# A four-layer graph network on one core: second-layer gathers with two slots, edge-network jobs spread over ScalarE's chunk steps, and gate scaling on VectorE

## The chip, the core and the metric

The kernel runs on one core of a Trainium2 chip. The core has TensorE (matmuls; its weight loads are a row of their own in the profile), VectorE, ScalarE and GpSimd, and SyncE, which here only issues DMAs. In the profile they are PE and PEld, DVE, ACT, POOL and SP. The metric is the device time of one execution in microseconds; lower is better.

## What is computed

12,500 nodes with 48 features each, 400,000 edges sorted by `dst`, and four layers, each closed by a residual and a normalization over the features:

```python
x = _layernorm(x + L0(x, edge_index, edge_attr_32, W1, b1, W2, b2))   # relu MLP of (x[dst], x[src], edge), summed by dst
x = _layernorm(x + L1(x, src, dst, W, b))                             # x[src] summed by dst, normalized by degrees, relu(h @ W.T + b)
x = _layernorm(x + L2(x, edge_index, W, b))                           # norm * x[dst] summed by src, relu(agg @ W.T + b)
x = _layernorm(x + L3(x, edge_index, edge_attr_40, edge_weight, node_type, node_vec, ...))
```

The last layer has an edge network, which doesn't depend on x:

```python
gate = silu(edge_attr @ W1.T + b1) @ W2.T + b2
gate = gate + adapt_logit                              # one number per edge
cw   = where(distances < CUTOFF, 0.5 * (cos(pi * distances / CUTOFF) + 1.0), 0.0)
msg  = gate * h[dst] * (cw * mj)[:, None]
agg  = segment_sum(msg, src, num_segments=N)
```

In the kernel's form the gate of an edge is `gate * cw + adapt_logit * cw`: one product and one sum with a number per edge, called `cwg` and `cwa`.

## The kernel before

Edges lie in tiles of 128 (one edge per partition), 25 tiles to a group (`GT`), 125 groups (`NG`). A group is cut in five chunks of five tiles (`NCH`, `CT`). Each layer is a pass over the 125 groups, followed by an epilogue over the nodes. Every engine has its own program, a loop over groups (`Fori`), and they meet only in semaphores: `wait_ge` waits for a count, `then_inc` raises it when an instruction or a DMA is complete. An engine works in its program's order, and so does each DMA queue.

**First layer** (`pass0`): not touched by the change.

**Second layer** (`pass1`, from L959). Of a group's 25 tiles, 15 (`ST`) get their source rows by an indirect DMA of GpSimd each (L1079), into the single buffer `rows`, after SyncE has loaded their ids into `sd` (L1041, three DMAs, one for each chunk of five tiles). Both wait for `row_free`, which TensorE raises when it has used the chunk's rows of the group before. SyncE first loads all ids of the group (L1035). VectorE's group begins with register loads (numbers of bodies and windows, and tile starts, L1149 to L1151), then three casts of the ids (L1158 to L1160) and key comparisons (L1172). TensorE builds adjacency counts (L1293), multiplies them with the node table (L1312), and at the end of a group sums the gathered rows (L1338). ScalarE copies the counts (L1066) and writes zeros to the message buffer in memory.

**Third and fourth layer** (`scatter_pass`, from L1543, called with layer 2 and layer 3; `gated` is true in the last). For each group SyncE loads the edges' ids (L1661), five windows of the node table (L1667) and, last, the group's per-edge data: `esr` in the third layer; distances and the stored gates `gin` in the fourth. VectorE makes one-hots (L1792), TensorE looks up the rows with them (L1897) in PSUM banks `look[c]`, and the messages `msg` are made from these: by a copy of ScalarE in the third layer (L1986), and by VectorE's product with `gate` in the fourth (`take`, L1801). ScalarE also puts the row's place (`uring`, L1988) and clears the bank after it is taken (L1992). GpSimd then scatters each of the 25 tiles with an indirect DMA (L1727) into a buffer in memory sorted by `src`. From group 40 on (`READ0`) the groups are "reading": sorted messages of earlier groups come back (SyncE), VectorE makes one-hots of 128x1280 (L1758), TensorE sums the blocks (L1863), VectorE adds them up (L1770).

In the first 40 groups of both these layers stand the **jobs**: the edge network's work for the last layer. One job covers one group's edges in five items. An item is: features loaded (SyncE, `load_features`, L1685), a hidden product (TensorE, L1870), a silu (ScalarE, L1949), the gates' products (TensorE, L1877), a copy from PSUM (ScalarE, L1956) and a store of the gates to memory, which ScalarE issues (L1959). `GATES2 = (39, 0, 0)` and `GATES3 = (8, 31, 78)`: the third layer has 39 groups with a double job (ten items), the fourth 8 with a double and 31 with a single one (five items).

The order around the change is written out by hand. TensorE does `look_up(g)` and then `jobs(g - 1)`. SyncE does `load_edges(g)` and then `load_features(g)`, whose DMAs wait item by item for the hidden products of the job before, since `eat` has one slot. ScalarE does, in `group(g)`: in the fourth layer 25 scalings that make `gate` from `gin` (L1976), each with a scale and a bias per partition; then `begin(c)` for the chunks, and `clear_look(c - 1)` after each; then, fourth layer, `cut_weights(g + 1)`; then all items of `jobs(g)`. `begin(c)` waits until the scatters of that chunk of the group before have landed, and `clear_look(c)` until VectorE has taken the chunk:

```python
                begin(0)
                for c in range(1, NCH):
                    begin(c)
                    clear_look(c - 1)
                clear_look(NCH - 1)
                if gated and many >= 0:
                    cut_weights(g + 1)
                if many > 0:
                    jobs(g, many)
```

Of the kernel before, what the change touches and what calls it, by code (L numbers as in the profile page):

```python
# [98 lines left out]
def bc(ap, shape):  # L99
    return ap.to_broadcast(shape)  # L100
# [837 lines left out]
def load_bodies(eng, who, pl, r, g):  # L938
# [4 lines left out]
    eng.load(regs, r["meta1"][0:1, ds(g, 1), DT:DT + 3])  # L943
# [10 lines left out]
def pass1(nc, pl, a, d, r, ps):  # L954
# [21 lines left out]
    with Stage(nc, "l1") as s:  # L976
        ids = s.sb("ids", [P, 2, GT, 2], I32)
        sd = s.sb("sd", [P, ST, 2], I32)
        rows = s.sb("rows", [P, ST, F])
# [38 lines left out]
        sd_in, gat = ([s.sem(f"{k}{c}") for c in range(SC)] for k in ("sd_in", "gat"))  # L1018
# [51 lines left out]
        @block.gpsimd  # L1070
        def _(pool):
            with pool.Fori(0, NG) as g:
                _bodies, before, _last = load_bodies(pool, "pool", pl, r, g)
                for c in range(SC):
                    pool.wait_ge(sd_in[c], (g + 1) * 16)
                    pool.wait_ge(row_free, before * SC + c + 1)
                    pool.nop(nofuse=True)
                    for t in range(c * CT, (c + 1) * CT):
                        pool.indirect_dma_start(rows[:, t, :], None, d["y1"], bass.IndirectOffsetOnAxis(  # L1079
                            ap=sd[:, t, 0:1], axis=0)).then_inc(gat[c], 16)  # L1080

        @block.vector
        def _(dve):
# [64 lines left out]
            def group(g, part):  # L1148
                starts32, rounds, _before, _last = load_group(dve, "dve", pl, r, g)  # L1149
                bodies, before, _last = load_bodies(dve, "dve", pl, r, g)  # L1150
                dve.load(starts, r["meta1"][0:1, ds(g, 1), 0:DT])  # L1151
                dve.reg_mov(step, 0)
                dve.reg_alu(left, rounds, WN, ALU.mult)
                dve.reg_alu(left, left, -WN, ALU.add)
# [5 lines left out]
                v.tensor_scalar(digits[:, 1, :], mine[:, :, 0], P.bit_length() - 1, None, ALU.arith_shift_right).then_inc(self_id, 1)  # L1160
                dve.wait_ge(self_id, g * 9 + 3)
# [1250 lines left out]
```

## Time and profile before

| | before |
|---|---|
| median of 3 runs (lowest, highest) | 25989.83 us (25975.83, 26004.07) |
| the profiled execution | 25983.92 us |
| its span | 25982.2 us |
| PE busy | 11445.1 us, 44% of the span |
| PEld busy | 9637.4 us, 37% |
| DVE busy | 9725.5 us, 37% |
| ACT busy | 4118.2 us, 16% |
| POOL busy | 11079.1 us, 43% |
| mean granted clock of TensorE | 0.637 of full speed |

The difference between the profiled execution and its span is what lies around the program. Busy time is the time in which an engine works on an instruction; two engines may be busy at once, and a share of the span is a mean over stages that have little in common. The layers lie in the span as follows: first layer to about 6400 us, second from 6489 to about 11400, third from 11501 to about 18700, fourth from 18812 to about 25860; the epilogues lie between and behind.

### The profile page before, as it was taken

How to read it: one execution, taken by the hardware profiler on the slowest of the kernel's cores; microseconds unless marked ns; L12 is line 12 of the kernel's file. 1: busy time of each engine (PE TensorE's matmuls, PEld its weight loads, DVE VectorE, ACT ScalarE, POOL GpSimd, SP SyncE). 2: the span in 40 equal slices, each digit the busy share in tenths (PEclk: the TensorE clock that was granted, in tenths of full speed). 3: DMA queues.
4: the chain of work that ended last, by engine and by line, in shares of the span. 5: the costliest groups of instructions: out<-in, count | busy, mean ns of one | idle time of the engine just before them, and what ended most of it. 6: DMA issues, size and time to landing. Idle time of an engine off the chain costs nothing. (4 is left out here: it accounts for less than half of the span.)

```text
span 25982.2 us, 304731 instructions
## 1 busy us (share of the span) xinstructions
PE 11445.1 (44%) x63600; PEld 9637.4 (37%) x63601; DVE 9725.5 (37%) x26262; ACT 4118.2 (16%) x11323; POOL 11079.1 (43%) x11411
## 2 busy tenths in 40 slices
PE   5555555555555555544444333333532233333334
PEld 5444545445333333332323333333421123333334
DVE  3444444444554444441011343333501123333335
ACT  1000000001111111112221010010132222222221
POOL 3444444444333333333333444444334444444443
PEclk9999999999555555555555555555555555555555
DMA  4222222222111111112222112111221121122121
GB/s 96 64 64 64 64 64 65 65 64 62 31 30 31 30 31 31 32 47 64 62 61 62 53 54 55 53 54 54 52 61 55 54 56 55 55 56 56 55 55 48
DMA packets 1610938, 1406.86 MB, mean 54 GB/s; under 512 B 1018792, under 2 KB 1477691, under 8 KB 1606446
## 3 DMA queue, kind: packets, MB, share of 16 engines
q1 hardware_dynamic: 633320, 636.64, 9.5%
q0 software_dynamic: 410000, 462.80, 7.6%
q10 hardware_dynamic: 567508, 306.27, 4.3%
q8 instruction: 31, 0.51, 0.0%
q14 instruction: 79, 0.65, 0.0%
HBM read 984.46 MB, written 420.15 MB: 54 GB/s over the span
## 5 line engine op out<-in xcount | busy, mean ns | idle before, releaser
L1727 POOL DMA_INDIRECT order<-l_msg,l_uring x6250 | 6066.4, 971 | 7893.9 <-ACT l_uring L1988 6072.3
L1863 PE MATMUL ps<-l_ordb,l_ohs 128*128 128x49 f32 x15040 | 3325.6, 412 | 5000.8 <-DVE acc L1770 2796.4
L1863 PEld LDWEIGHTS ps<-l_ordb,l_ohs 128*128 128x128 f32 x15040 | 3255.8, 331 | 5070.5 <-DVE acc L1770 2887.7
L545 POOL DMA_INDIRECT l_rows<-btab,l_sd x3125 | 2986.9, 956 | 3359.6 <-DMA l_sd<-in_sd 2168.2
L1079 POOL DMA_INDIRECT l_rows<-y,l_sd x1875 | 1820.1, 971 | 3069.0 <-DMA l_sd<-in_sd 2535.7
L1770 DVE TENSOR_TENSOR acc<-acc,ps 128x49 f32 x7520 | 1527.0, 206 | 3982.9 <-DMA btab<-pro_stb 2093.5
L701 PE MATMUL ps<-l_ohe,l_hid 128*128 128x32 f32 x6250 | 1370.1, 366 | 2613.4 <-issue 2613.2
L701 PEld LDWEIGHTS ps<-l_ohe,l_hid 128*128 128x128 f32 x6250 | 1435.4, 323 | 2564.0 <-issue 2563.0
L1870 PE MATMUL ps<-l_eat,l_w 80*96 80x384 f32 x1250 | 980.9, 888 | 1591.1 <-DMA l_rows<-y,l_sd 1343.3
L1293 PE MATMUL ps<-l_okey,l_hlo 128*128 128x294 bf16 x2520 | 760.4, 423 | 2088.5 <-ACT l_adj L1066 697.0
L686 PE MATMUL ps<-l_rhs,l_lhs 64*128 x6250 | 1422.0, 423 | 284.5 <-issue 110.8
L1897 PE MATMUL ps<-l_win,l_oht 96*128 x6250 | 559.6, 241 | 2164.8 <-DVE l_oht L1792 1691.3
L1976 ACT ACTIVATE l_gate<-l_gin,l_cwa,l_cwg 128x48 f32 (+1 forms) x3125 | 1008.2, 413 | 3108.4 <-DVE l_cwa L1784 3021.5
L686 PEld LDWEIGHTS ps<-l_rhs,l_lhs 64*128 64x128 f32 x6250 | 1350.9, 328 | 345.6 <-issue 345.6
L1066 ACT ACTIVATE l_adj<-ps 128x588 f16<-128x588 f32 x1260 | 797.2, 665 | 4047.6 <-issue 2636.1
L731 ACT ACTIVATE l_hid<-l_rows 128x640 f32<-128x640 f32 x625 | 460.4, 737 | 5754.6 <-DVE l_rows L622 5527.1
L1804 DVE TENSOR_TENSOR l_prod<-ps,l_esr 128x160 f32<-128x160 f32 x625 | 202.4, 324 | 2962.5 <-ACT l_uring L1988 1968.1
L1897 PEld LDWEIGHTS ps<-l_win,l_oht 96*128 96x128 bf16 x6250 | 366.9, 123 | 2357.7 <-issue 2357.7
L1312 PEld LDWEIGHTS ps<-l_adj,yhm 128*96 128x96 f16 x12348 | 997.4, 182 | 488.4 <-DVE acc L1146 349.6
L1293 PEld LDWEIGHTS ps<-l_okey,l_hlo 128*128 128x128 bf16 x2520 | 176.4, 108 | 2666.2 <-issue 1379.8
L652 DVE TENSOR_TENSOR acc<-acc,ps 128x32 f32 x625 | 118.1, 189 | 2724.7 <-PEq L705 2648.9
L1758 DVE TENSOR_TENSOR l_ohs<-ps,l_ordb 128x1280 f32<-128x1280 f32 x752 | 1114.0, 1483 | 55.7 <-issue 38.8
(312 smaller groups left out, 15684.1 us busy)
## 6 DMA issues: line engine op xcount, KB each, us to landing
l_ordb<-order SPq DMA_DIRECT2D x752, 250.0 KB
l_dstb<-ids SPq DMA_DIRECT2D x250, 600.0 KB
order<-l_msg,l_uring POOLq DMA_INDIRECT x6250
order<-l_zero ACTq DMA_DIRECT2D x125, 775.0 KB
l_eat<-in_ea40P SPq DMA_DIRECT2D x625, 120.0 KB, 2.1
gates<-l_made ACTq DMA_DIRECT2D x625, 120.0 KB, 1.7
l_gin<-gates SPq DMA_DIRECT2D x125, 600.0 KB
l_rows<-btab,l_sd POOLq DMA_INDIRECT x3125
```

What stands on the lines that cost most here:

```text
L545: pool.indirect_dma_start(rows[:, t, :], None, d["btab"], bass.IndirectOffsetOnAxis(ap=sd[:, t, 0:1], axis=0)).then_inc(gat[c], 16)
L686: last = t.matmul(pre[c % 2][:, j * P:(j + 1) * P], lhs[:, c * CE + j * P:c * CE + (j + 1) * P], window, start=True, stop=True)
L701: last = t.matmul(hacc[:, c, :], hid[:, c * CT + j, :], ohe[:, c * CT + j, :], start=(j == 0), stop=(j == CT - 1))
L1079: pool.indirect_dma_start(rows[:, t, :], None, d["y1"], bass.IndirectOffsetOnAxis(ap=sd[:, t, 0:1], axis=0)).then_inc(gat[c], 16)
L1293: done = t_.matmul(pair[t % 2][:, h, :], hlo[:, t % BUILT, :], okey[:, t % BUILT, h * HB * WD:(h + 1) * HB * WD], start=True, stop=True)
L1312: done = t_.matmul(packed, r["yhm"][:, b, :], adj[:, b, :], start=(b == 0), stop=(b == NB - 1))
L1727: pool.indirect_dma_start(d["order"], bass.IndirectOffsetOnAxis(ap=uring[:, t:t + 1], axis=0), msg[:, t, :], None).then_inc(sc[c], 16)
L1758: v.tensor_tensor(ohs[b][:, :, :], bc(count_row[:, None, :], [P, RB[b], P]), bc(lo, [P, RB[b], P]), ALU.is_equal).then_inc(ohs_ready, 1)
L1770: v.tensor_tensor(cols, cols, red[b % 2][:, k * MW:(k + 1) * MW], ALU.add).then_inc(agg_added, 1)
L1863: done = t.matmul(red[b % 2][:, k * MW:(k + 1) * MW], ohs[b][:, k, :], ordb[b][:, k, 0:MW], start=True, stop=True)
L1870: t.matmul(zps, w1[:, :], eat[:, i // NCH, i % NCH, :], start=True, stop=True).then_inc(z_ready, 1)
L1976: done = nc.scalar.activation(gate[:, t, 0:F], gin[:, ds(g % 2, 1), t, :].rearrange("p o f -> p (o f)"), ACT.Identity, bias=cwa[:, t:t + 1 ...
```

## The change

Second layer. `sd` and `rows` get two slots. SyncE loads a group's `sd` in one DMA, after a new semaphore `group_done` says that TensorE has finished the group two before, and waits until it has landed. GpSimd's gathers wait for that and, from the second group on, for the landing of the same chunk's gathers of the group before; no longer for `row_free`. TensorE's and GpSimd's loops are unrolled by two, so that the slot is a constant. SyncE and GpSimd no longer load the body counts into registers. VectorE does its three casts ahead of the register loads, and two of its three loads become one.

Third and fourth layer. ScalarE's `group(g)` takes the items of `jobs(g - 1)`, a fifth of them after each chunk step: one or two items after `begin(c)` and `clear_look(c - 1)`. The last `clear_look` and `cut_weights` come behind the last items. Group 0 then has no items and the groups 1 to 39 have them. In the first 40 groups of the fourth layer the scaling of gates leaves ScalarE: VectorE does it with one product and one sum over the group, between its one-hots and its takes. The programs of SyncE, TensorE and GpSimd are the same in these layers.

```diff
@@ second layer (pass1) @@
-        sd = s.sb("sd", [P, ST, 2], I32)
-        rows = s.sb("rows", [P, ST, F])
+        sd = s.sb("sd", [P, 2, ST, 2], I32)
+        rows = s.sb("rows", [P, 2, ST, F])
...
-                _bodies, before, _last = load_bodies(sp, "sp", pl, r, g)
...
-                for c in range(SC):
-                    sp.wait_ge(row_free, before * SC + c + 1)
-                    sp.nop(nofuse=True)
-                    sp.dma_start(sd[:, chunk_cols(c), :], a["sd"][:, ds(g * GT + c * CT, CT), :]).then_inc(sd_in[c], 16)
+                sp.wait_ge(group_done, g + 1)
+                sp.nop(nofuse=True)
+                sp.dma_start(sd[:, ds(g % 2, 1), :, :].rearrange("p o t k -> p (o t) k"), a["sd"][:, ds(g * GT, ST), :]).then_inc(sd_in, 16)
+                sp.wait_ge(sd_in, (g + 1) * 16)
+                sp.nop(nofuse=True)
...
-            with pool.Fori(0, NG) as g:
-                _bodies, before, _last = load_bodies(pool, "pool", pl, r, g)
+            def gather(g, slot, behind):
+                pool.wait_ge(sd_in, (g + 1) * 16)
+                pool.nop(nofuse=True)
                 for c in range(SC):
-                    pool.wait_ge(sd_in[c], (g + 1) * 16)
-                    pool.wait_ge(row_free, before * SC + c + 1)
-                    pool.nop(nofuse=True)
+                    if behind:
+                        pool.wait_ge(gat[c], g * (16 * CT))
+                        pool.nop(nofuse=True)
                     for t in range(c * CT, (c + 1) * CT):
...
+            with pool.Fori(0, 1) as g:
+                gather(g, 0, False)
+            with pool.Fori(0, NG // 2) as h:
+                gather(2 * h + 1, 1, True)
+                gather(2 * h + 2, 0, True)
...
             def group(g, part):
-                starts32, rounds, _before, _last = load_group(dve, "dve", pl, r, g)
-                bodies, before, _last = load_bodies(dve, "dve", pl, r, g)
-                dve.load(starts, r["meta1"][0:1, ds(g, 1), 0:DT])
...
                 v.tensor_scalar(digits[:, 1, :], mine[:, :, 0], P.bit_length() - 1, None, ALU.arith_shift_right).then_inc(self_id, 1)
+                starts32, rounds, _before, _last = load_group(dve, "dve", pl, r, g)
+                bodies, before, _last = load_bodies(dve, "dve", pl, r, g, starts)
...
+                pe.sem_inc(group_done, 1)
@@ third and fourth layer (scatter_pass) @@
+                if gated and not reading:
+                    dve.wait_ge(edge_in, (g + 1) * EDGE)
+                    dve.wait_ge(coef_ready, g + 1)
+                    v.tensor_tensor(gate[:, :, 0:F], gin[:, ds(g % 2, 1), :, :].rearrange("p o t f -> p (o t) f"),
+                                    bc(cwg[:, :].rearrange("p (t o) -> p t o", o=1), [P, GT, F]), ALU.mult).then_inc(self_gate, 1)
+                    dve.wait_ge(self_gate, g + 1)
+                    v.tensor_tensor(gate[:, :, 0:F], gate[:, :, 0:F], bc(cwa[:, :].rearrange("p (t o) -> p t o", o=1), [P, GT, F]), ALU.add).then_inc(gate_ready, NCH)
...
-            def jobs(g, many):
-                silu(g, many, 0)
-                for i in range(many * NCH):
+            def some_jobs(g, many, c):
+                if many and c == 0:
+                    silu(g, many, 0)
+                for i in range(c * many, (c + 1) * many):
                     if i + 1 < many * NCH:
                         silu(g, many, i + 1)
                     copy_made(g, many, i)
...
-                if gated:
+                if gated and reading:
                     act.wait_ge(edge_in, (g + 1) * EDGE)
                     act.wait_ge(coef_ready, g + 1)
                     for c in range(NCH):
                         make_gates(c)
                 begin(0)
+                some_jobs(g - 1, many, 0)
                 for c in range(1, NCH):
                     begin(c)
                     clear_look(c - 1)
+                    some_jobs(g - 1, many, c)
                 clear_look(NCH - 1)
-                if gated and many >= 0:
+                if gated and not end:
                     cut_weights(g + 1)
-                if many > 0:
-                    jobs(g, many)
...
             for begin, end, many in spans:
-                with act.Fori(max(begin, 1), end) as g:
-                    group(g, False, many)
+                with act.Fori(begin + 1, end + 1) as g:
+                    group(g, False, False, False, many)
```

## Rows read from the trace of the kernel before

**Rows 1.** Stretches: from:to, length, busy us (instructions) of engines, PEclk, DMA share, GB/s.
```profile
6700.00:11300.00 4600.00, 2350.09 (x18874) 1469.08 (x18874) 2288.61 (x7801) 752.88 (x1190) 1716.69 (x1770) 0.56 0.13 31
11583.22:14074.11 2490.89, 1051.64 (x3885) 728.49 (x3885) 261.81 (x482) 522.65 (x1481) 896.98 (x925) 0.50 0.22 62
14138.83:14170.70 31.87, 1.84 (x25) 1.66 (x25) 7.21 (x15) 5.90 (x25) 24.26 (x26) 0.50 0.20 54
14276.63:18439.39 4162.76, 1635.79 (x8506) 1532.07 (x8505) 1660.16 (x4619) 410.94 (x1620) 1964.06 (x2026) 0.50 0.20 54
18812.12:19376.86 564.74, 225.28 (x840) 154.68 (x840) 51.90 (x113) 179.58 (x511) 194.35 (x200) 0.50 0.22 62
19376.86:21094.00 1717.14, 470.12 (x1950) 310.23 (x1950) 194.70 (x421) 491.04 (x1591) 728.70 (x750) 0.50 0.20 55
21150.82:21185.75 34.93, 1.94 (x25) 1.28 (x25) 6.13 (x13) 12.80 (x39) 24.28 (x26) 0.50 0.13 37
21297.95:25627.74 4329.79, 1600.03 (x8505) 1513.58 (x8505) 1614.36 (x4699) 960.22 (x3483) 1966.89 (x2025) 0.50 0.20 55
```

**Rows 2.** The page's costliest groups: count, busy us, mean ns, idle before, its releaser.
```profile
L1727 POOL DMA_INDIRECT order<-l_msg,l_uring x6250 | 6066.4, 971 | 7893.9 <-ACT l_uring L1988 6072.3
```

**Rows 3.** Time line, job group, third layer: start, us, engine, line [idle before, releaser].
```profile
12712.16 0.37 ACT L1956 ACTIVATE l_made<-ps 128x240 f32<-128x240 f32 x1 [0.63 <-PE ps L1877]
...
12717.17 0.37 ACT L1956 ACTIVATE l_made<-ps 128x240 f32<-128x240 f32 x1 [0.63 <-PE ps L1877]
...
12720.86 0.34 SPq L1661 DMA_DIRECT2D l_dstb<-ids  x1
12721.83 5.29 SPq L1667 DMA_DIRECT2D l_win<-y  x5
12721.84 0.37 ACT L1956 ACTIVATE l_made<-ps 128x240 f32<-128x240 f32 x1 [1.72 <-PE ps L1877]
...
12725.38 0.96 POOL L1727 DMA_INDIRECT order<-l_msg,l_uring  x1 [35.64 <-ACT l_uring L1988]
...
12732.50 0.82 DVE L1792 TENSOR_TENSOR l_oht<-ps,l_dstb 96x640 bf16<-96x640 f32 x1 [2.08 <-issue]
...
12744.13 0.51 PE L1897 MATMUL ps<-l_win,l_oht 96*128 x5 [2.29 <-DVE l_oht L1792]
...
12755.95 0.97 POOL L1727 DMA_INDIRECT order<-l_msg,l_uring  x1 [0.30 <-issue]
...
12761.92 1.59 PE L1870 MATMUL ps<-l_eat,l_w 80*96 80x384 f32 x2 [17.28 <-DMA l_rows<-y,l_sd]
```

**Rows 4.** Time line of a single-job group of the fourth layer.
```profile
20036.04 0.97 POOL L1727 DMA_INDIRECT order<-l_msg,l_uring  x1 [0.30 <-issue]
...
20052.88 8.05 ACT L1976 ACTIVATE l_gate<-l_gin,l_cwa,l_cwg 128x48 f32 x25 [2.05 <-issue]
...
20062.42 0.97 POOL L1727 DMA_INDIRECT order<-l_msg,l_uring  x1 [25.41 <-ACT l_uring L1988]
...
20066.77 3.75 DVE L1792 TENSOR_TENSOR l_oht<-ps,l_dstb 96x640 bf16<-96x640 f32 x5 [0.39 <-issue]
```

**Rows 5.** Time line at the head of a group of the second layer.
```profile
8018.12 1.64 SPq L1041 DMA_DIRECT2D l_sd<-in_sd  x3
...
8020.63 0.95 POOL L1079 DMA_INDIRECT l_rows<-y,l_sd  x1 [18.83 <-DMA l_sd<-in_sd]
...
8025.01 0.35 DVE L1158 CAST l_nodes<-l_ids 128x25 f32 x1 [6.56 <-issue]
...
8025.67 0.95 POOL L1079 DMA_INDIRECT l_rows<-y,l_sd  x1 [0.30 <-issue]
...
8026.25 0.76 DVE L1172 TENSOR_TENSOR l_begun<-l_first_tile,l_tile_no 28x588 f32<-28x588 f32 x1
...
8026.93 0.95 POOL L1079 DMA_INDIRECT l_rows<-y,l_sd  x1 [0.30 <-issue]
```

**Rows 6.** The page's DMA issues: KB each, median us from issue to landing.
```profile
l_eat<-in_ea40P SPq DMA_DIRECT2D x625, 120.0 KB, 2.1
```

More of the change, by code:

```diff
@@ L935, in _, with load_bodies @@
                     scale(c - 2)
-def load_bodies(eng, who, pl, r, g):
+def load_bodies(eng, who, pl, r, g, starts=()):
     if f"{who}_bodies" not in r["regs"]:
@@ L942, in load_bodies @@
     regs = r["regs"][f"{who}_bodies"]
-    eng.load(regs, r["meta1"][0:1, ds(g, 1), DT:DT + 3])
+    eng.load(list(starts) + regs, r["meta1"][0:1, ds(g, 1), DT - len(starts):DT + 3])
     most = pl.NG * pl.ND
@@ L1017, in pass1 @@
         hist_in, ids_in, ids_used = s.sem("hist_in"), s.sem("ids_in"), s.sem("ids_used")
-        sd_in, gat = ([s.sem(f"{k}{c}") for c in range(SC)] for k in ("sd_in", "gat"))
+        sd_in, group_done = s.sem("sd_in"), s.sem("group_done")
+        gat = [s.sem(f"gat{c}") for c in range(SC)]
         zs, z_out = s.sem("zs"), s.sem("z_out")
@@ L1160, in group @@
                 v.tensor_scalar(digits[:, 1, :], mine[:, :, 0], P.bit_length() - 1, None, ALU.arith_shift_right).then_inc(self_id, 1)
+                starts32, rounds, _before, _last = load_group(dve, "dve", pl, r, g)
+                bodies, before, _last = load_bodies(dve, "dve", pl, r, g, starts)
+                dve.reg_mov(step, 0)
+                dve.reg_alu(left, rounds, WN, ALU.mult)
+                dve.reg_alu(left, left, -WN, ALU.add)
                 dve.wait_ge(self_id, g * 9 + 3)
@@ L1281, in _, with group @@
             pe.wait_ge(first_set, PARTS)
-            def group(g):
+            def group(g, slot):
                 bodies, before, _last = load_bodies(pe, "pe", pl, r, g)
@@ L1337, in group @@
                         for j in range(CT):
-                            done = t_.matmul(hacc[:, c, :], rows[:, c * CT + j, :], ohe[:, c * CT + j, :],
+                            done = t_.matmul(hacc[:, c, :], rows[:, slot, c * CT + j, :], ohe[:, c * CT + j, :],
                                              start=(j == 0), stop=(j == CT - 1))
@@ L1352, in _ @@
                         t_.matmul(cumf[:, j * NB:CT * NB], ones[:, :], hist[:, part, 0:(CT - j) * NB], start=False, stop=False, skip_group_check=True)
-                with pe.Fori(pl.begin[part], pl.begin[part] + GROUPS[part]) as g:
-                    group(g)
+                begin, slot = pl.begin[part], pl.begin[part] % 2
+                with pe.Fori(0, GROUPS[part] // 2) as h:
+                    group(begin + 2 * h, slot)
+                    group(begin + 2 * h + 1, 1 - slot)
+                if GROUPS[part] % 2:
+                    with pe.Fori(begin + GROUPS[part] - 1, begin + GROUPS[part]) as g:
+                        group(g, slot)
 def epilogue1(nc, pl, a, d, r, ps):
@@ L1969, in _, with group @@
                 cut_weights(0)
-            def group(g, head, many):
+            def group(g, head, reading, end, many):
                 _starts, _rounds, _before, last = load_group(act, "act", pl, r, g)
@@ L2013, in _ @@
             for begin, end, many in spans:
[L2014 to L2017 removed]
+                with act.Fori(begin + 1, end + 1) as g:
+                    group(g, False, False, False, many)
+            with act.Fori(READ0, NG - 1) as g:
+                group(g, False, True, False, 0)
             with act.Fori(NG - 1, NG) as g:
[L2019 removed]
+                group(g, False, True, True, 0)
             act.wait_ge(w_in, 8 * 16)
```

16 lines of the change are left out of this document (6 added, 10 removed).

## The prediction

> **What bounds the kernel now.** I read the profile's page first, then windows laid from the first indirect DMA of one group to that of another, then the time line of single groups. The page gives GpSimd 43% and TensorE 44% of the span, so no engine is full over the whole. The chain of waits that ended last covers the final microseconds alone, so the reading goes by stages.
>
> The windows [rows 1] give a period for each kind of group. Second layer: 4600.00 us for 118 groups (1770 gathers at 15 each), 38.98 us. Third layer: 2490.89 us for 37 groups with a double job (925 scatters at 25), 67.32; 31.87 for the one group with neither job nor reading; 4162.76 for 81 groups that read back, 51.39. Fourth layer: 564.74 / 8 = 70.59 for the double-job groups, 1717.14 / 30 = 57.24 for the single-job ones (31 in all), 34.93 for the one without, 4329.79 / 81 = 53.45 for those that read. In the third and fourth layers the granted clock is 0.50 in every row, the lower level (1.2 GHz), so I expect no gain or loss by clock there.
>
> A scatter takes 971 ns [rows 2], and 0.30 us lie before each [rows 3]: 25 x 1.275 = 31.9 us, the whole period of the bare group. So GpSimd's 25 scatters are the floor. A job group of the third layer shows what lies on top [rows 3]: GpSimd starts at 12725.38 after 35.64 us of idleness that ScalarE's uring ends, its last scatter ends at 12755.95 + 0.97 = 12756.92, and only at 12761.92 does TensorE begin the next job's hidden product (L1870). ScalarE's copies then come two to 5.01 us (12712.16 and 12717.17), ten of them one after another, while GpSimd waits. Scatters and jobs take turns: 31.9 + 35.4 = 67.3. A single-job group of the fourth layer is alike [rows 4]: GpSimd ends at 20037.01 and is idle for 25.41 us, the last 8.05 of them behind ScalarE's 25 gate scalings (L1976).
>
> The third thing to see is why the engines don't run through. TensorE's hidden product followed the last scatter by 12761.92 - 12756.92 = 5.0 us, although its data had long been there: while GpSimd issues a long run of indirect DMAs, the other engines come nearly to a stop, and they go on some us after it. The read-back groups price it: there GpSimd is idle for 51.39 - 31.87 = 19.5 us, with (8506 + 8505 + 4619 + 1620) / 81 = 287 instructions of the other engines, 68 ns each; in the fourth layer (53.45 - 31.87) / 311 = 69 ns. I take it as a price of each instruction placed beside a scatter run.
>
> **The change, part by part.** Durations are of the profiled execution: 25,983.92 us, span 25,982.2; the median of the runs shown, 25,989.83, lies 5.9 above, and I add that at the end.
>
> *Jobs amid chunk steps, third layer.* Nothing is removed: ten silus, ten copies and ten stores of gates on ScalarE's queue, and TensorE's products, stand between the five chunk steps of the next group. The ScalarE chain per chunk is two items (5.0 us) and a step (1.3 us, an estimate from 5.90 us of ACT time in the bare group, [rows 1], over five), 6.3 us, against 5 x 1.275 = 6.4 of scatters: they fit beside each other if both run freely. Instructions of the other engines: (3885 + 3885 + 482 + 1481) / 37 = 263. Priced as in the read-back groups: 31.9 + 263 x 0.069 = 50.0. I add one release of 5.0 us, since the last items and the next group's look-up again come behind a run: 55.0. Bounds: the bare group, 31.9, and now, 67.3. The value nearest to the kind of work is the reading group, 51.4. Gain 39 x (67.3 - 55.0) = 480.
>
> *The same, fourth layer, with scaling on VectorE.* For the first 40 groups 25 instructions leave ScalarE (8.05 us, [rows 4]) and two 128x1200 operations come to VectorE. Nearest rows: 3.75 us for five 96x640 [rows 4] are 1.17 ns per element and lane, 0.76 us for 28x588 [rows 5] are 1.29; so 1.4 to 1.55 us each, and I take 3.0 for both. They stand ahead of the takes, on which GpSimd waits in this layer. Doubles: 840 + 840 + 113 + 511 over 8 are 288 instructions, less 25, plus 2, 265: 31.9 + 18.3 + 5.0 = 55.2, gain 8 x (70.6 - 55.2) = 123. Singles: 1950 + 1950 + 421 + 1591 over 30 are 197, so 174: 31.9 + 12.0 + 5.0 = 48.9, gain 31 x (57.2 - 48.9) = 257. Bounds 34.9 and 70.6 or 57.2. The new wait of VectorE (edges loaded, coefficients ready) has the takes queued behind it, and GpSimd behind these.
>
> The row of VectorE's operation with two SBUF inputs bears on this: it runs from 8026.25 to 8027.01, and the gathers beside it start at 8025.67 and 8026.93, 1.26 apart as elsewhere [rows 5]; nothing is held up. The Trainium skill, "SBUF — State Buffer", section "SBUF: two separate sides", says that VectorE and GpSimd share a port pair as an exclusive lock, which a VectorE operation with two SBUF inputs takes against a GpSimd operation that reads SBUF, and that the loser blocks for the whole instruction. By that the scaling would hold GpSimd up by 40 x 3.0 = 120 us in all where a run is under way; by the row it is nothing, and the sum goes by the row; the other case is a rival below.
>
> *SyncE's order there.* Its loop is unchanged, but not what it waits for. Feature loads of a job wait for the job before it, and the next group's window loads stand behind them. Now the windows are issued at 12720.86 to 12721.83 + 5.29 = 12727.12 and used a scatter run later (look-up at 12744.13, [rows 3]). Afterwards they are issued as late but wanted at once. I cost it inside the 18 us that a group has beyond its scatters; without that cover it is the second rival.
>
> *Second layer.* The gathers' rows get two slots, so 15 gathers (18.9 us) begin a group earlier. Now they begin at 8020.63, three us after SyncE's ids at 8018.12 [rows 5], and end near 8039.5, half a period before the next group's at about 8059.6: they are already covered, and I price their move at nothing. SyncE's new wait (group done) holds back its ids and those of the next group, GpSimd's new wait is for gathers that landed a group ago. VectorE loses one of three register loads and its casts come first; it stands idle for 6.56 us before the casts [rows 5]. The gain lies between nothing and a third of it, 2.2; nearer nothing, since as many registers are loaded: 0.6, an estimate. 125 x 0.6 = 75. Bounds: -125 (1 us lost per group where early gathers take from the engines' pace) to +150.
>
> Sum: 480 + 123 + 257 + 75 = 935. 25,983.9 - 935 + 5.9 = 25,055; I say 25,050.
>
> **Rivals.**
> - *GpSimd alone bounds the groups* (the stop is a matter of waits that go): 34.9 for each kind, 39 x 32.4 + 8 x 35.7 + 31 x 22.3 + 75 = 2,315, about 23,670. For it: the bare groups; against: the reading groups, which have their work interleaved and reach 51 to 53.
> - *A new wait at the change of group.* From the last copy at 12721.84 to the last window load at 12727.12 and, an estimate, 2 us of landing (feature loads take 2.1 from issue to landing, [rows 6]) are 7.3 us that nothing covers; in the fourth layer the one-hots (3.75) and the scaling (3.0) come behind, 6.8. Groups 62.3, 62.5 and 55.7: 39 x 5.0 + 8 x 8.1 + 31 x 1.5 + 75 = 381, about 25,610. For it: SyncE's order. Against: engines that have been slowed need those us in any case.
> - *VectorE's scaling holds the scatters up.* Two operations of 1.5 us with both inputs in SBUF, in 40 groups with a run under way: 40 x 3.0 = 120 more than the forecast, 25,170. Against: the row beside the gathers [rows 5]; for: none here is as long.
> - *Slower: the release is paid at every chunk.* If each chunk's five scatters stop the others, and ScalarE's items then hold back the next chunk's, a chunk costs 6.4 + 5.0 release + 5.0 items + 1.3 = 17.7, a group 88.5; doubles likewise; singles (6.4 + 5.0 + 2.5 + 1.0) x 5 = 74.5. 39 x 21.2 + 8 x 17.9 + 31 x 17.3 - 75 = 1,431 more, about 27,420. It decides from a release of 67.3 / 5 - 12.7 = 0.8 us per chunk. For it: the 5.0 us above. Against: after a run has begun at 12725.38 the one-hot at 12732.50 still runs at its pace [rows 3], and a chunk's run is 6.4 us.
> - *It doesn't do what it says:* ScalarE still works in turn with GpSimd, because a chunk's uring waits for the scatter of the group before; no difference.
>
> **How the numbers follow.** Forecast 0.61, the new wait 0.17, the scatters held up 0.03 (inside the forecast's own range), slower 0.10, GpSimd alone 0.06, no difference 0.03. Without a release the forecast gives 39 x 17.3 + 8 x 20.4 + 31 x 13.3 + 75 = 1,325, or 1,400 with the second layer's upper bound: 24,590. With two releases 285 + 83 + 102 + 75 = 545, or 345 with the lower bound: 25,640; that is the forecast's own range. The new wait without the second layer's gain reaches 25,690, so the range is 24,590 to 25,700; outside lie the last three cases, 0.19. About 0.2% (52 us) is what a measurement of this kernel can tell from no change: faster 0.87, same 0.03, slower 0.10.
>
> **What would show it.** Period of the 39 job groups of the third layer: 50 to 60 (forecast), under 40 (GpSimd alone), over 60 with GpSimd idle at the first chunk alone (new wait), over 75 with five idle stretches (slower). Fourth layer 55 and 49. GpSimd's idle time in front of its first scatter should drop from 35.64 us to under 15. L1976 must count 85 x 25 = 2125, VectorE show 80 new 128x1200 operations near 1.5 us. Second layer 38.4. Reading groups stay at 51.4 and 53.5; if they move, the price per instruction is wrong. The forecast is wrong if the periods miss 50 to 60, whatever the sum.

## Result and profile after

The changed kernel takes 24,873.26 us (median of 8 runs, 24,840.88 to 24,892.16) against 25,985.38 before (8 runs): a ratio of 0.9568, with a 95% interval of 0.9558 to 0.9578, or 1,112 us less. The forecast was 25,050, which is 177 too slow; its sign and range held, its terms less so. The profiled execution has a span of 24,833.4 us. Chips differ: the kernel before took 25,883, 25,718 and 25,678 us beside the three sets of experiments. So whole times are compared below by their ratio to the kernel before on the same chip.

The windows by stage, as in [rows 1], run from the first indirect DMA of a group to that of a later one (the second layer's is a stretch of 4000 us). The stretches are the second layer, 39 job groups and 84 reading groups of the third, and 8 double-job, 31 single-job and 84 reading groups of the fourth. Columns are as there.

```profile
6700.00:10700.00 4000.00, 1999.20 (x17261) 1279.16 (x17259) 2073.89 (x7130) 688.41 (x1090) 1572.53 (x1618) 0.60 0.14 33
11328.09:13286.33 1958.24, 1122.63 (x4095) 777.81 (x4095) 263.00 (x507) 640.93 (x1640) 942.18 (x976) 0.50 0.29 83
13286.33:17581.46 4295.13, 1692.66 (x8810) 1587.26 (x8810) 1716.43 (x4777) 425.51 (x1680) 2029.14 (x2100) 0.50 0.20 54
17933.11:18432.07 498.96, 233.45 (x844) 155.34 (x845) 75.14 (x128) 123.69 (x319) 193.63 (x200) 0.50 0.25 69
18432.07:20042.86 1610.79, 485.64 (x2012) 319.37 (x2010) 288.75 (x496) 274.09 (x898) 750.26 (x775) 0.50 0.22 61
20042.86:24532.32 4489.46, 1659.94 (x8820) 1571.14 (x8820) 1674.23 (x4872) 995.78 (x3612) 2033.11 (x2100) 0.50 0.20 55
```

Divided by the groups these are 37.1 (39.0 before; 1618 gathers at 15 a group), 50.2 (67.3), 51.1 (51.4), 62.4 (70.6), 52.0 (57.2) and 53.4 us (53.5). From layer to layer, first indirect DMA to first indirect DMA, the two profiled executions differ so:

| stretch | before, us | after, us | less | forecast |
|---|---|---|---|---|
| second layer with its epilogue | 5012.4 | 4791.3 | 221 | 75 |
| third layer, groups 0 to 40 | 2669.6 | 2003.8 | 666 | 480 |
| third layer, groups 40 to 124 | 4320.0 | 4295.1 | 25 | 0 |
| fourth layer, groups 0 to 40 | 2373.6 | 2142.3 | 231 | 380 |
| fourth layer, groups 40 to 124 | 4495.4 | 4489.5 | 6 | 0 |

The sum is 1,149, the difference of the spans. Two terms were too small by 332 together and one too large by 149.

The granted clock of the second layer's stretch, a mean between the two levels, is 0.60 against 0.56 before [rows 1], and TensorE's products take 18.5 us a group (1999.20 for 107.9 groups) against 19.9 (2350.09 for 118). In the third and fourth layers it is 0.50 in all rows of both kernels.

What a job group of the third layer consists of now stands in its time line; this is the stretch that answers to [rows 3].

```profile
12180.30 0.96 POOL L1743 DMA_INDIRECT order<-l_msg,l_uring  x1 [11.69 <-ACT l_uring L2012]
12180.87 1.59 PE L1893 MATMUL ps<-l_eat,l_w 80*96 80x384 f32 x2 [0.61 <-PE ps L1920]
...
12188.47 0.37 ACT L1979 ACTIVATE l_made<-ps 128x240 f32<-128x240 f32 x1 [0.63 <-PE ps L1900]
...
12190.84 0.97 POOL L1743 DMA_INDIRECT order<-l_msg,l_uring  x1 [4.50 <-ACT l_uring L2012]
...
12202.30 0.97 POOL L1743 DMA_INDIRECT order<-l_msg,l_uring  x1 [0.30 <-issue]
12204.54 0.37 ACT L1979 ACTIVATE l_made<-ps 128x240 f32<-128x240 f32 x1 [5.95 <-issue]
...
12206.93 0.97 POOL L1743 DMA_INDIRECT order<-l_msg,l_uring  x1 [3.66 <-ACT l_uring L2012]
...
12218.37 0.97 POOL L1743 DMA_INDIRECT order<-l_msg,l_uring  x1 [0.30 <-issue]
12218.50 0.37 ACT L1979 ACTIVATE l_made<-ps 128x240 f32<-128x240 f32 x1 [5.62 <-remote]
...
12221.92 5.30 SPq L1683 DMA_DIRECT2D l_win<-y  x5
12224.89 3.75 DVE L1808 TENSOR_TENSOR l_oht<-ps,l_dstb 96x640 bf16<-96x640 f32 x5 [10.85 <-DMA l_dstb<-ids]
...
12229.24 1.86 PE L1920 MATMUL ps<-l_win,l_oht 96*128 x25 [14.72 <-DMA l_win<-y]
12229.79 0.37 ACT L2010 ACTIVATE l_msg<-ps 128x240 f32<-128x240 f32 x1 [7.02 <-PE ps L1920]
...
12231.12 0.97 POOL L1743 DMA_INDIRECT order<-l_msg,l_uring  x1 [11.79 <-ACT l_uring L2012]
```

Three waits of GpSimd are left; the means are over the 39 groups, above the 0.30 us that lie ahead of every scatter. Ahead of the second chunk it waits 4.2 us on average (4.50 in the lines): its first five scatters are done at 12186.35, but its first items begin only behind the look-up, and their hidden products (TensorE), silus and copies (ScalarE) follow each other from 12180.87 to 12188.84; only then ScalarE puts the next chunk's place. Ahead of the fourth chunk it waits 2.5 us on average. Here ScalarE's copy has a hole of 5.95 us ahead of it beside a run of ten scatters and goes on at 12204.54, 1.3 us after the run's last one (12203.27); so the next chunk's place comes late and GpSimd waits 3.66. This is the stop of the prediction, now twice in a group.

At the change of group it waits 11.5 us on average (11.79 here). The windows are issued from 12221.92 to 12227.22, land 2.0 later, and only then come look-up, copy and place. That is the second rival's chain, but it doesn't begin with the last copy: SyncE had issued the last feature load at 12211.92. Between that and the next group's ids lie ten instructions of its own (registers, a branch, a load of a register, a wait that is met):

```profile
12211.92 0.70 SPq L1701 DMA_DIRECT2D l_eat<-in_ea40P  x1
12221.31 0.01 SPq L1677 DMA_DIRECT2D l_dstb<-ids  x1
```

They took 9.4 us beside the last scatters. In the kernel before, where no scatter ran, it was 2.2 us from the last feature load to the ids at 12720.86 [rows 3]:

```profile
12718.66 0.32 SPq L1685 DMA_DIRECT2D l_eat<-in_ea40P  x1
```

One of these instructions in the changed kernel, and the same one where no long run stood beside it (third layer, the experiment on the lead):

```profile
L1704 SPq ALU_OP  x1: 703/703/703, 12212.6 to 12212.6; - x1
```

```profile
L1704 SPq ALU_OP  x1: 33/33/33, 12140.5 to 12140.5; - x1
```

So the stop has a form that the prediction didn't see: not a standstill with a release at its end, but instructions that go on at some 0.7 us each. Over the third and fourth layers of this trace, register and branch instructions of SyncE and VectorE have a median of 41 and 46 ns where GpSimd is idle, and of 700 ns from the eleventh scatter of an unbroken run on. What holds them up, no run shows.

In the fourth layer the change of group is longer:

```profile
18986.46 0.00 SPq L1688 DMA_DIRECT2D l_gin<-gates  x1
18990.18 0.32 ACT L1962 ACTIVATE l_under<-l_dist,l_six  x1 [9.66 <-DMA l_gin<-gates]
...
18991.59 0.19 DVE L1797 SCALAR_TENSOR_TENSOR l_cwg<-l_under,l_cut 128x25 f32 x1 [10.94 <-ACT l_cut L1968]
...
18992.49 3.74 DVE L1808 TENSOR_TENSOR l_oht<-ps,l_dstb 96x640 bf16<-96x640 f32 x5 [0.39 <-issue]
...
18996.71 1.41 DVE L1814 TENSOR_TENSOR l_gate<-l_gin,l_cwg 128x1200 f32<-128x1200 f32 x1 [0.27 <-issue]
...
18998.22 1.41 DVE L1817 TENSOR_TENSOR l_gate<-l_gate,l_cwa 128x1200 f32<-128x1200 f32 x1
18999.10 0.58 ACT L1972 ACTIVATE l_sil<-ps,l_b 96x384 f32<-96x384 f32 x1 [6.66 <-PE ps L1893]
...
19000.85 0.97 POOL L1743 DMA_INDIRECT order<-l_msg,l_uring  x1 [15.21 <-DVE l_msg L1824]
```

Here the gates have to land before ScalarE's weights, these stand ahead of VectorE's coefficients, and one-hots and scaling follow, before GpSimd may begin: 15.21 us of waiting in a single-job group.

### The profile page after: what moved, and what is told of

It is laid out like the page before. It is cut to its first block and busy times, and to the rows that moved or that the text cites. A ratio compares the mean times of both kernels' runs of the same rounds, so it can differ in the third digit from the quotient of the medians.

```text
span 24833.4 us, 300511 instructions
## 1 busy us (share of the span) xinstructions
PE 11304.6 (46%) x63600; PEld 9577.5 (39%) x63601; DVE 9802.3 (39%) x26342; ACT 3906.5 (16%) x10412; POOL 11051.1 (45%) x11410
## 5 line engine op out<-in xcount | busy, mean ns | idle before, releaser
L1900 PEld LDWEIGHTS ps<-l_w,l_sil 97*128 97x128 f32 x3750 | 913.8, 329 | 1269.4 <-issue 1266.7
L1900 PE MATMUL ps<-l_w,l_sil 97*128 97x96 f32 (+1 forms) x3750 | 868.0, 403 | 842.0 <-ACT l_made L1979 582.4
L1322 PEld LDWEIGHTS ps<-l_adj,yhm 128*96 128x96 f16 x12348 | 943.2, 173 | 579.6 <-DVE acc L1156 357.7
L2000 ACT ACTIVATE l_gate<-l_gin,l_cwa,l_cwg 128x48 f32 (+1 forms) x2125 | 684.4, 413 | 3054.8 <-DVE l_cwa L1800 3054.8
L1808 DVE TENSOR_TENSOR l_oht<-ps,l_dstb 96x640 bf16<-96x640 f32 x1250 | 936.2, 812 | 546.5 <-DMA l_dstb<-ids 459.0
```

The source lines that it names most:

```text
L1322: done = t_.matmul(packed, r["yhm"][:, b, :], adj[:, b, :], start=(b == 0), stop=(b == NB - 1))
L1808: v.tensor_tensor(oht[:, chunk_edges(c)], bc(nid[:, c:c + 1], [WK, CE]), dstb[:, ds((g % 2) * GE + c * CE, CE)], ALU.is_equal).then_inc(oh ...
L1900: done = t.matmul(gps[:, 2 * q * F:2 * q * F + wide], sil[:, i % 2, q * P:(q + 1) * P], w2[:, 0:wide], start=True, stop=True)
```

## Experiments

**The parts alone.** Each is the kernel before with one part of the change's diff, on one chip.

Second layer alone:

> The kernel before with the second layer's part of the change alone (two slots, early gathers, VectorE's head), third and fourth layer as before. In the traces the second layer, from its first gather to the third layer's first scatter, went from 5012 to 4791 us, 221 less, where the forecast had 75. If the part gains this by itself: about 25,765 (0.9915). If the forecast's price was right and the rest comes from what the other layers do: about 25,910 (0.997).

Measured: 0.9925 (0.9909 to 0.9942), 195 us less. The gain belongs to the part itself; the forecast's 75 falls.

VectorE's head alone, with rows and ids in one slot:

```diff
-                starts32, rounds, _before, _last = load_group(dve, "dve", pl, r, g)
-                bodies, before, _last = load_bodies(dve, "dve", pl, r, g)
-                dve.load(starts, r["meta1"][0:1, ds(g, 1), 0:DT])
...
+                starts32, rounds, _before, _last = load_group(dve, "dve", pl, r, g)
+                bodies, before, _last = load_bodies(dve, "dve", pl, r, g, starts)
```

> The kernel before with VectorE's head of a second-layer group alone changed (casts first, two register loads merged); one slot, gathers as before. Forecast's price: 0.6 us a group, 75 less, about 25,910 (0.997). If a register load costs its full third of the 6.56 us: 2.2 us a group, 275 less, about 25,710, and the slots bring nothing. If it is nothing, the second layer's gain is that of the early gathers: about 25,985.

Measured: 0.9979 (0.9969 to 0.9988), 57 us less, 0.46 a group against the 0.6 of the forecast. So the head was priced well and the other 138 us came with the slots.

Jobs amid the chunk steps, scaling left on ScalarE (`if gated:` in place of `if gated and reading:` ahead of its 25 scalings):

> The kernel before with the jobs amid the chunk steps in both layers, gates still scaled on ScalarE, second layer as before. Third layer as in the changed kernel, about 690 less by either theory. Fourth layer: if groups cost their scatters plus 69 ns per instruction plus a release (the forecast's theory), doubles 56.8 and singles 50.5, together 318 less, about 24,980. If the chain at the change of group sets the period (windows and gates loaded late, then scaling, then takes), ScalarE's 8.05 us of scaling stand in it in place of VectorE's 3.0: 5 us per group worse than in the changed kernel, singles about 57 and doubles about 64, some 30 less in all, about 25,265.

Measured: 0.9669 (0.9652 to 0.9685), 857 less. The third layer's first 40 groups took 1988.5 us, as in the changed kernel. The fourth layer's took 2200.1, about 170 less than on this chip before (2370.3 where only the second layer was changed). That lies between the two expectations: neither the price per instruction (318) nor the chain alone (30).

Scaling on VectorE alone, jobs behind the chunk steps:

> The kernel before with the scaling on VectorE in the fourth layer's first 40 groups alone; jobs stand after the chunk steps as before. If the 8.05 us of scaling stood on the path between jobs and scatters and VectorE's two operations lie beside the jobs: singles about 49, doubles about 62.5, 320 less, about 25,665 (0.988). If instructions beside a scatter run set the price: 23 fewer at 69 ns, 1.6 us a group, 63 less, about 25,920 (0.998).

Measured: 0.9936 (0.9920 to 0.9953), 176 less, all in the fourth layer's first 40 groups (2196.9). Between the expectations again. So the two edits gain 170 and 173 by themselves, but together 231 (in the changed kernel, on another chip); that they fill the same idle time of GpSimd fits this and isn't shown apart. The 173 are 4.3 us a group; the time line of this kernel shows a part of why scaling brought less than its 8.05:

```profile
19993.07 0.97 POOL L1727 DMA_INDIRECT order<-l_msg,l_uring  x1 [0.30 <-issue]
...
19994.17 1.41 DVE L1798 TENSOR_TENSOR l_gate<-l_gin,l_cwg 128x1200 f32<-128x1200 f32 x1 [0.28 <-issue]
19994.34 2.08 POOL L1727 DMA_INDIRECT order<-l_msg,l_uring  x1 [0.30 <-issue]
19995.69 1.41 DVE L1801 TENSOR_TENSOR l_gate<-l_gate,l_cwa 128x1200 f32<-128x1200 f32 x1
19996.73 1.21 POOL L1727 DMA_INDIRECT order<-l_msg,l_uring  x1 [0.30 <-issue]
19998.24 0.97 POOL L1727 DMA_INDIRECT order<-l_msg,l_uring  x1 [0.30 <-issue]
```

The scatter that begins during the first product takes 2.08 us in place of 0.97, the one that begins during the second 1.21: 1.35 us in this group. Which of the two came first decides. Of the 80 scatters of the layer that began while a product ran, 78 were longer by what was left of it less 0.13 us (here 1.11 where 1.24 were left, and 0.24 where 0.37 were). The other two began with the product and kept their length, as did the 27 that had begun ahead of one. That is 35 us in all, 0.9 a group; the rest of the missing gain is open. The smaller product of [rows 5] does the same to a gather that begins during it, in the kernel before:

```profile
6564.24 0.76 DVE L1172 TENSOR_TENSOR l_begun<-l_first_tile,l_tile_no 28x588 f32<-28x588 f32 x1
6564.35 1.48 POOL L1079 DMA_INDIRECT l_rows<-y,l_sd  x1 [0.30 <-issue]
```

The gather takes 1.48 us in place of 0.95. One that begins when less than 0.13 us are left keeps its 0.95, as the one at 8026.93 in [rows 5].

**The change of group.** In the changed kernel SyncE's load of edges goes one group ahead, so that it no longer stands behind the last feature load:

```diff
-            for begin, end, many in spans:
-                with sp.Fori(begin, end) as g:
-                    load_edges(g)
+            with sp.Fori(0, 1) as g:
+                load_edges(g)
+            for begin, end, many in spans:
+                with sp.Fori(begin, end) as g:
+                    load_edges(g + 1)
                     load_features(g, many)
-            with sp.Fori(JOBS, READ0) as g:
-                load_edges(g)
```

> The changed kernel with SyncE's load_edges one group ahead (load_edges(g + 1) stands before load_features(g)). After the change GpSimd is idle for 11.5 us ahead of a third-layer job group's first scatter and 15 to 21 us in the fourth layer. If that is the chain of late window and gate loads (5.3 us of issue and 2 of landing behind the last feature load): 7 to 9 us less in 39 groups of the third layer and 6 less in 40 of the fourth, about 540 less than the changed kernel, 24,330 (0.936 of before). If instructions beside scatter runs set the period (the forecast's price), GpSimd only waits elsewhere: no change, 24,870 (0.957).

Measured: 0.9384 (0.9369 to 0.9400), against 0.9568 with the change alone: 1.84% of 25,985, some 478 us. Its windows, job groups of the third layer, then doubles and singles of the fourth:

```profile
11174.87:12904.13 1729.26, 1158.74 (x4095) 774.16 (x4095) 269.21 (x506) 640.49 (x1639) 941.94 (x975) 0.50 0.33 95
...
17545.16:17942.28 397.12, 234.98 (x844) 154.83 (x845) 75.18 (x128) 122.89 (x319) 193.61 (x201) 0.50 0.32 89
17942.28:19418.92 1476.64, 485.40 (x2012) 319.51 (x2010) 288.62 (x496) 269.95 (x898) 750.59 (x775) 0.50 0.24 67
```

That is 44.3, 49.6 and 47.6 us a group, with the instruction counts of the changed kernel. The chain was on the path, and 50.0 was no floor. How the gain divides shows better beside a kernel on the same chip: the one of the next heading, whose added silu changes no time, took 1863.2 us for the third layer's first 40 groups and 2237.5 for the fourth's; with edges ahead they take 1761.1 and 1906.4. So in these profiles 102 us came in the third layer and 331 in the fourth.

In the fourth layer ScalarE's weights then go ahead too, to the fourth chunk step (group 39 keeps them at its end):

```diff
...
+                    if early and c == NCH - 2:
+                        cut_weights(g + 1)
                     some_jobs(g - 1, many, c)
                 clear_look(NCH - 1)
-                if gated and not end:
+                if gated and not end and not early:
...
```

> As the kernel with edges ahead, and in the fourth layer's job groups cut_weights(g + 1) stands at the fourth chunk step in place of behind the last items, so that VectorE's coefficients and one-hots of the next group can run beside the last scatters. Chain theory: some 2 us of ScalarE and up to 4 of VectorE leave the change of group, 2 to 6 us in 39 groups, 80 to 230 less than with edges ahead alone. Price theory: no change.

Measured: 0.9305 (0.9277 to 0.9333), 205 less than with edges ahead alone, at the upper end of what the chain foretold. The fourth layer's first 40 groups went from 1906.4 to 1689.9 us.

**Table loads.** The changed kernel holds 99 loads of ScalarE's function tables where the one before holds 10; two stand in each double-job group. One silu ahead of the loops takes them out (6 loads are left):

```diff
...
             act.wait_ge(zeros_set, 1)
+            nc.scalar.activation(warm[:, :], zero[:, :], ACT.Silu)
             act.sem_inc(look_zero, NCH)
```

> The changed kernel with one silu of 128x1 ahead of ScalarE's loops of the third and fourth layer. The changed kernel loads ScalarE's function tables twice in each double-job group (89 more loads than before, 1.28 us each); this one has none in the loops. If all of them lie on the path: 114 less, 24,760 (0.9525). If only the one between the first chunk step and the first silu does: 47 x 1.28 = 60 less, 24,815 (0.9545). If the items have slack beside the scatters: no change.

Measured: 0.9576 (0.9560 to 0.9592), no difference from 0.9568. A load takes 1.28 us in the trace, as the Trainium skill, "ScalarE: Activation LUTs", section "What ACT_TABLE_LOAD costs", states (about 1283 ns). That no time was gained means that ScalarE has slack for it here. With all three together:

> Edges ahead, cut_weights early and the silu ahead of the loops together. Without the wait for windows both table loads of a group lie open: the sum of the three, 24,330 - 80 - 114 = about 24,140 (0.929) by the chain theory. By the price theory 24,870 less at most 60.

Measured: 0.9302 (0.9284 to 0.9319), 23,927 us on a chip where the kernel before took 25,718. That is the kernel with the two earlier loads and nothing more from the table loads; both are 2.8% faster than the changed kernel.

**The price per instruction.** 40 memsets more in each third-layer group, in VectorE's takes (one run):

```diff
...
+                        for k in range(8):
+                            v.memset(pad[:, c * 8 + k:c * 8 + k + 1], 0.0)
```

> The changed kernel with 40 more VectorE instructions in each third-layer group (memsets of 128x1 that nobody waits for, eight behind each take). If an instruction beside a scatter run costs 69 ns, as the forecast priced it: 2.8 us in each of 124 groups, job groups 52.8 and reading groups 53.9, about 340 more. If VectorE's time off the path counts nothing: no change, 50.0 and 51.1.

Fewer scatters, so that the output lacks a fifth of the third layer's messages (one run):

```diff
...
-                    for t in range(c * CT, (c + 1) * CT):
+                    for t in range(c * CT, c * CT + SCAT):
```

> The changed kernel with 20 of 25 scatters in each third-layer group (the last tile of each chunk isn't scattered, so that the output lacks a fifth of the messages). If the other engines' work adds to GpSimd's run, as the forecast has it: 6.4 us less in each group, job groups 43.6, reading groups 44.7, about 790 less. If the other engines set the reading groups by themselves: 51.1 as before there, and in job groups no more than the gaps allow, 0 to 6 us.

The window over the 84 reading groups of the third layer, with 40 more instructions:

```profile
13145.11:17670.49 4525.38, 1700.89 (x8810) 1588.80 (x8810) 1812.69 (x8137) 426.64 (x1680) 2029.14 (x2100) 0.50 0.18 52
```

And the same stretch with five scatters fewer (the last tile of each chunk left out):

```profile
12869.02:16554.09 3685.07, 1692.23 (x8810) 1586.11 (x8810) 1709.11 (x4777) 425.88 (x1680) 1629.43 (x1681) 0.50 0.22 61
```

53.87 and 43.87 us, beside 51.01 on the same chip in the next experiment, whose third layer is that of the changed kernel. So 40 memsets cost 2.86 us (71 ns each; VectorE's busy time in the stretch rose by 92 us, the stretch by 240), and five scatters give back 7.14 us. In reading groups both sums agree with the forecast's rule (53.9 and 44.7). But the 71 ns are a mean of two very different prices. In a reading group of the memset kernel:

```profile
14002.78 0.17 DVE L1830 MEMSET l_pad<- 128x1 f32 x8
...
14017.05 0.06 DVE L1830 MEMSET l_pad<- 128x1 f32 x1
14018.17 0.06 DVE L1830 MEMSET l_pad<- 128x1 f32 x1 [1.06 <-issue]
14019.57 0.06 DVE L1830 MEMSET l_pad<- 128x1 f32 x1 [1.34 <-issue]
14020.97 0.06 DVE L1830 MEMSET l_pad<- 128x1 f32 x1 [1.34 <-issue]
...
14025.87 0.06 DVE L1830 MEMSET l_pad<- 128x1 f32 x1 [1.34 <-issue]
```

The eight behind the first take run through in 0.17 us, the eight behind the fourth need 8.9. Over the 83 reading groups from group 41 on, the five batches together occupy 13.3 us of VectorE on average, of which the group's length shows 2.86.

In the job groups each batch took 0.17 us, and their price there hangs on what one compares with. These two kernels have job groups of 50.7 and 44.3 us, with 11.6 and 10.6 us of waiting at the change of group, as in the changed kernel's profile (50.2, with 11.5, on another chip): beside that the memsets cost 0.5 us and five scatters gave back 5.9. Beside the experiment on the lead, on the same chip (46.1, with 5.6 us of waiting at the change of group), it would be 4.6 and 1.8. The first comparison is the one of like patterns; by it the price of 71 ns doesn't hold in job groups.

**The lead of the gathers.** `pe.sem_inc(group_done, 1)` in place of 2: the gathers begin only when the group just before is finished.

> The changed kernel with group_done preset to 1 in place of 2: the second layer's gathers of a group begin when TensorE has finished the group just before, as they did before the change, so that the second slot gives no lead. The layer's part of the change gained 195 us by itself, the head alone 57. If the lead of a group makes the rest: about 110 to 140 more, 25,000 (0.9615). If it is something else that came with the slots (fewer register loads on SyncE and GpSimd, one id load in place of three, a later start in the group): no change, 24,873 (0.957).

Measured: 0.9602 (0.9586 to 0.9618). The second layer took 4835.0 us against 4702.9 in the last experiment, on the same chip and with the changed second layer. By this the lead is worth most of what the slots brought, 132 us; by the whole times (0.9602 against 0.9568, on different chips) some 87, with about 50 either way. The granted clock of this layer was 0.60 in both, so that the lead's gain isn't the clock's.

**Two chunk steps ahead of the first items**, on top of the three edits:

```diff
                 begin(0)
-                some_jobs(g - 1, many, 0)
...
                     clear_look(c - 1)
...
-                    some_jobs(g - 1, many, c)
+                    some_jobs(g - 1, many, c - 1)
                 clear_look(NCH - 1)
+                some_jobs(g - 1, many, NCH - 1)
```

> The kernel with edges ahead, early cut_weights and the silu ahead of the loops, its jobs' items shifted by one chunk step: two chunk steps stand ahead of the first items, and the last fifth behind the last clear_look. If GpSimd's gaps inside a group (5.7 and 2.8 us in the third layer, 5.4 in single-job groups of the fourth) come of items standing ahead of the next chunk step, they go: about 8 us less in 39 groups and 5 in 39, some 500 less, 0.911. If the engines stop beside a long scatter run and do their items afterwards, the time only moves to the change of group: no gain, 0.930.

Measured: 0.9352 (0.9337 to 0.9368), slower than the 0.9302 without it. In the third layer GpSimd's mean wait ahead of the second chunk went (5.8 us to nothing), which bears out that the items ahead of that chunk made it; but those ahead of the first and fourth grew from 2.2 to 8.9 and from 2.8 to 5.9 us. The third layer's first 40 groups lost 149 us, the fourth's stayed (1681.9 against 1687.5; the two kernels ran on different chips). So a longer run of scatters moved the waiting to the change of group and the fourth chunk.

## Why the prediction was right, and where it was wrong

- **GpSimd and the jobs take turns, and interleaving ends this.** Right. GpSimd's idle time ahead of a group's first scatter fell from 35.6 to 11.5 us in the third layer [rows 3], and 666 us of the gain come from there.
- **The price per instruction, 69 ns.** Right as a mean where it was read, in reading groups, by the memsets (71 ns) and the scatters; as a mechanism it is wrong, as eight memsets pass in 0.17 us away from a long run of scatters, and each takes 0.7 us or more beside one. Carried over to job groups it was wrong as a floor: 44.3 us with edges ahead, and 41.75 in the fourth layer's single-job groups with all three edits (1294.11 / 31), lie below the 50.0 and 43.9 that it gave. The 50.2 of the changed kernel agrees with 50.0 by accident: it is 31.7 of scatters (25 of 0.967 and 0.30), 11.5 of waiting at the change of group and 7.0 of waits inside.
- **"They fit beside each other", 6.3 us of ScalarE against 6.4 of scatters.** Wrong for the first chunk: its items begin only after the look-up, and 4.2 us of GpSimd's waiting ahead of the second chunk come from this, which the sum has at nothing.
- **One release of 5.0 us more in each group.** Wrong as a term on top in the third layer: 55.0 forecast, 50.2 measured, 186 us of the sum. The stop is there, but much of it lies in SyncE's ten instructions at the change of group (9.4 us in place of 2.2) and is a part of the same wait as the late windows.
- **SyncE's order, "inside the 18 us that a group has beyond its scatters".** Wrong. This step was the fourth layer's error: doubles 62.4 (forecast 55.2), singles 52.0 (48.9), 149 us together. Moving the loads, and then the weights, ahead took the time out. So the likeliest case was right in the third layer by its size, the second rival in the fourth by its mechanism. That this rival gave 62.5 for the doubles is luck: its text puts the one-hots and the scaling (6.8) behind the windows (7.3), but its sum adds only 7.3 to the doubles and only 6.8 to the singles (55.7, too much).
- **The prediction's own sign, 50 to 60 us in the job groups.** The third layer's 50.2 lies just inside, the fourth's doubles (62.4) outside. The same third-layer code took 46.1 in the experiment on the lead, outside as well. By this sign the mechanism is only partly confirmed, whatever the sum.
- **The scaling's length.** 1.41 us an operation, within the 1.4 to 1.55 that was taken.
- **VectorE's scaling holds no scatter up.** Wrong, and misread from [rows 5]: the gather at 8025.67 had begun ahead of the product, and the one at 8026.93 began when 0.08 us of it were left. In the same trace a gather that began early in the same product took 1.48 us in place of 0.95 (lines at the scaling alone). By the Trainium skill, "SBUF — State Buffer", section "SBUF: two separate sides", the lock of the shared ports would do this, and the trace agrees where VectorE began first. The page has the lock bind either way; here a product that began while a scatter ran took its usual 1.41 us (27 cases), so that by the profile it wasn't held up. The scatters' delay cost 0.9 us a group where jobs follow the chunk steps, a third of the 3.0 of that rival. In the changed kernel it costs 0.7 us in all, as only 3 scatters ran beside its 80 operations: the scaling falls into GpSimd's wait.
- **Second layer.** The head's 0.6 us came out at 0.46 and the groups at 37.1 us (38.4 forecast). The early gathers "at nothing" were the wrong step: 138 us. The lead accounts for most of that by the stage's time, although even without it the last gather of a group had ended some 17 us before TensorE began with the rows (8154.86 and 8171.65). Whether the higher granted clock of this layer (0.56 before, 0.58 with the head alone, 0.60 with the slots) is a cause of the rest or follows from it, no run separates. What carries the lead is open, too: with it, VectorE's idle time ahead of its rank product was 2.4 us a group shorter (618.6 us over 116 groups against 874.8 over 113).
- **What was not seen.** The two table loads a group; they turned out to cost nothing.
- **Open.** The same code of the third and fourth layers gave 50.2 and 52.0 us (job groups, singles) in the changed kernel's profile and 46.1 and 55.0 in the experiment on the lead, on another chip. In the third layer the difference lies mainly at the change of group: SyncE's ten instructions took 8.9 us on average in the former and 2.7 in the latter, where they mostly came while no long run stood beside them. The memset kernel, on the chip of the latter, has 9.1 and 50.7, so that it isn't the chip alone. What decides where these instructions fall wasn't settled; layer by layer figures across chips therefore carry some 100 us of doubt.

## What to carry to other kernels

Work that is moved later into a loop takes along whatever is queued behind it: ask of each queue what its next entry waits for, and give the loads that open the next step a place ahead of those that wait for the moved work. A price fitted to one kind of group holds for that kind; before it is carried over, lay out the chain at the change of group and take the longer of the two. Before a row is taken to show that two operations don't disturb each other, see which began first, and look for a case of the other order. Two changes that fill the same wait needn't add up: here 170 and 173 gave 231.

## What the hardware showed

Beside an unbroken run of more than ten scatters (indirect DMAs of GpSimd), SyncE's and VectorE's register and branch instructions took some 0.7 us each in place of 0.04, and ScalarE showed holes of 5.6 to 6 us in the group shown; two chunk steps in a row ahead of the first items gained nothing. Forty memsets that nobody waits for cost 71 ns each on average in reading groups that seemed to have 20 us of GpSimd to spare, and 0.5 us in all in job groups, beside the profile of like pattern. A VectorE product with both inputs in SBUF lengthened an indirect DMA that began while it ran by what was left of it less about 0.13 us (0.97 to 2.08 beside 128x1200, 0.95 to 1.48 beside 28x588), and one that had begun ahead of it not at all.
